# Dividing attention outputs in the layout that transfers give them, and column tiles in the first layer's attentions of a two-layer decoder

## The chip, the cores and the metric

One core of a Trainium2 chip runs the whole program. The metric is the device time of one execution in microseconds (us); the kernel before takes 3,220.12 us, the median of three runs (3,219.56 to 3,221.94).

## The reference

A decoder of two layers on one sequence of 2,048 tokens, width 256, float32, with a context of 1,601 rows. In each layer: self attention, then cross attention to the context, then a feed-forward block, each with a residual and a layer norm. Cut to the steps that matter here:

```python
# layer 0: self attention, 8 heads of 32, windows: |query - key| <= 64
# layer 0: cross attention, 16 heads of 16, causal against the 1601 context rows
scores = jnp.einsum('bhqd,bhkd->bhqk', Q, K) / np.sqrt(HEAD_DIM)
causal = jnp.tril(jnp.ones((SQ, SKV), bool))
# layer 1: self attention over 2048 keys, cross attention over 1601 keys, 16 heads of 16, unmasked
p = jax.nn.softmax(scores, axis=-1)
o = jnp.einsum('bhqk,bhkd->bhqd', p, v)
x = layernorm(keep * x + o @ Wo + bo)
```

(A sketch of the reference's lines; keep is 1 or 2.) The feed-forward blocks, dense with GELU, with low-rank experts, and with eight routed experts, are not touched.

## The kernel before

Queries go in chunks of 512 (QC), keys in tiles of 128, heads in groups of four (GH). A *pair* is one key tile against one chunk for the four heads of a group; the stages below are chains of pairs. For a pair TensorE computes the scores with the keys on the partitions into the banks `ps_s` (`scores`), ScalarE takes two exponentials of 128x1024 out of them into `prob`, and TensorE multiplies by the values (`times_v`), with four heads side by side in tiles of 32 columns of the array, into the bank `ps_o`. The value rows hold a 1 after a head's 16 columns, so row 32j+16 of `ps_o` is the softmax's denominator of head j, below the 16 output rows 32j to 32j+15.

The maxima for the softmax come from a second set of products, with queries on the partitions (`Maxima.product` and `StepMaxima.product`), each of up to 128x512. VectorE reduces each (`reduce`, L684 and L1292); the negative maxima of a step are turned and sent by a DMA into an extra row of the query stack (`send`). These products run ahead of the pairs that use them, and are woven between the scores and the value products at four places of a pair. They share a ring of three banks `ps_m` with every other small product of the stage. `BankRing` and `Plan.set_ring` write the order of use down; `bank_free` makes TensorE wait until the user three places before has been read.

*First layer* (`attend`, once for the band attention, "a0", and once for the causal cross attention, "x0"). Four groups of heads; inside a group four chunks. A band group has 2, 2, 2, 2 pairs (two heads wide, 32 pairs in all), a cross group 4, 8, 12, 13 (148 in all). The last group has no maxima of a next group to compute, so its last 15 pairs have no max products. Scores and max products use all 128 columns of the array (L801, L806, L663), and the masks are added by products with a 128x128 identity (L794, L811, L670). After a chunk ScalarE copies `ps_o` to `o_raw`, TensorE turns it with four 128x128 transposes (L859), and VectorE divides.

*Second layer* (`decoder_attention`). Self attention (a1, 16 key tiles) and cross attention (x1, 13 key tiles) are one chain, written out by `Plan`: 32 *steps* of (attention, chunk, group), 256 + 208 = 464 pairs, chunks outermost, all products of scores and maxima already in four column tiles of 32 (L1470, L1279). A step has 64 max products of up to 512 keys, four or five in each pair, and ends with:
- `copy_o`, ScalarE: `ps_o` to `o_raw` after the first exponentials of the next step; it waits for the turn of the step before (L1594).
- `turn_out`, TensorE: four float32 transposes into a ring bank, at the end of the third pair of the next step (L1498).
- `normalise`, VectorE: a reciprocal of the 128x16 denominators and a 128x256 product into `o_tok` (L1715, L1717).

After the four steps of a chunk, `close_chunks` places, one query tile of 128 to a pair: `turn_tokens` (two transposes, L1508), `copy_tokens` (ScalarE, L1611), `out_product` (L1521), `add_product` (VectorE: residual and statistics), then the root, the scaling, and the transposes back (`turn_normed`). The next cross attention's projections (`unit`, `v`) stand in the same ring. SyncE's queue has, in the order of pairs: the send of maxima, the loads of the step three later (`load`: twelve DMAs, when the scores of a step are done, for the first max products of that later step, eight pairs on in the cross attention and eleven in the self attention), and stores. TensorE, VectorE and ScalarE each take their instructions strictly in the written order.

Of the kernel before, what the change touches and what calls it, by code (L numbers as in the profile page):

```python
# [30 lines left out]
P = 128  # L31
# [7 lines left out]
SH = 16  # L39
NSH = D // SH  # L40
# [588 lines left out]
class Maxima:  # L629
# [17 lines left out]
    def product(self, pe, g, entry, bank, s_product):  # L647
# [12 lines left out]
        for half in range(at.halves):  # L660
            rows = ROW_MASK + 1 if half == 0 else ROWS_SPLIT
            j = at.halves * h + half
            mm = pe.matmul(out, q_st[0:rows, slot, j, t * P:(t + 1) * P], k_st[0:rows, slot, j, k:k + w],  # L663
                           start=(half == 0), stop=(half == at.halves - 1 and not masked))
        if masked:
# [4 lines left out]
            mm = pe.matmul(out, cst["ident_bf"][:, :], m, start=False, stop=True)  # L670
# [29 lines left out]
def attend(nc, at, name, v_tok, parts_q, parts_k, o_tok, stacks, maxima, s_load, closing, cst, behind):  # L700
# [10 lines left out]
    with ExitStack() as ctx:  # L711
# [72 lines left out]
        def _(pe):  # L784
            def scores(g, c, k, kt, u, un, between):
# [3 lines left out]
                for hh in range(2):  # L789
                    h = 2 * u + hh  # L790
                    if at.kind == "band":
                        t = QT * c + 2 * kt
                        edge = 1 if t == 0 else 2 if t + 2 == NT else 0
                        pe.matmul(bank[:, hh, :], cst["ident_bf"][:, :], cst["band_k"][:, edge, :], start=True,  # L794
                                  stop=True)
                        for n, (lo, hi, q0) in enumerate(BAND_PARTS):
                            key, qs = at.key_start(t + n), t * P + q0
                            for half in range(HALVES):
                                rows = ROW_MAX + 1 if half == 0 else ROWS_SPLIT
                                j = HALVES * h + half  # L800
                                mm = pe.matmul(bank[:, hh, lo:hi], k_st[0:rows, bass.ds(slot(g), 1), j, key:key + P],  # L801
                                               q_st[0:rows, bass.ds(slot(g), 1), j, qs:qs + hi - lo],
                                               start=False, stop=True, skip_group_check=True)
                    else:
                        q0 = at.first_query(c, kt)
                        mm = pe.matmul(bank[:, hh, q0:QC],  # L806
                                       k_st[0:ROW_MAX + 1, bass.ds(slot(g), 1), h, kt * P:(kt + 1) * P],
                                       q_st[0:ROW_MAX + 1, bass.ds(slot(g), 1), h, c * QC + q0:(c + 1) * QC],
                                       start=True, stop=True)
                        if at.kind == "causal" and kt >= QT * c:  # L810
                            mm = pe.matmul(bank[:, hh, q0:q0 + P], cst["ident_bf"][:, :], cst["causal_k"][:, :],  # L811
                                           start=False, stop=True, skip_group_check=True)
# [283 lines left out]
class Plan:  # L1096
# [11 lines left out]
    TURN_AT = 2  # L1108

    def __init__(self, segments):  # L1110
# [3 lines left out]
        for s, (si, c, g) in enumerate(self.steps):  # L1114
# [5 lines left out]
        self.out_at = [self.first[s + 1] + (self.TURN_AT if s + 1 < len(self.steps) else 1)  # L1120
                       for s in range(len(self.steps))]
# [1582 lines left out]
```

## Time and profile before

| | before |
|---|---|
| median of three runs | 3,220.12 us |
| profiled execution | 3,225.91 us |
| its span, first to last instruction | 3,224.2 us |
| mean granted TensorE clock | 0.936 |
| busy: TensorE / VectorE / ScalarE / GpSimd | 2,839 / 2,067 / 1,569 / 224 us |

The stages in the profiled execution, from the span's start: band attention with its projection to some 270 us, cross attention 545 to 950, second layer's attentions 1,345 to 2,760, routed experts to the end. In a row of a window the columns are the stretch, its length, and for each engine the busy time and the number of instructions, then the granted clock (1.00 is 2.4 GHz, 0.50 is 1.2 GHz), the share of the DMA engines and GB/s. In a row of groups: line, engine, operation, out<-in, shapes, count, then busy us, mean ns of one, and the idle time ahead of them with what ended it. In a row of the timeline: start, length, engine, line, operation, count of merged instructions, and idle time before in brackets. Matmuls overlap in the pipeline, so their pace is read from the starts, not from the lengths. "97*32" is a product with 97 rows and 32 columns of the array.

### The profile page before, as it was taken

How to read it: one execution, taken by the hardware profiler on the slowest of the kernel's cores; microseconds unless marked ns; L12 is line 12 of the kernel's file. 1: busy time of each engine (PE TensorE's matmuls, PEld its weight loads, DVE VectorE, ACT ScalarE, POOL GpSimd, SP SyncE). 2: the span in 40 equal slices, each digit the busy share in tenths (PEclk: the TensorE clock that was granted, in tenths of full speed). 3: DMA queues.
4: the chain of work that ended last, by engine and by line, in shares of the span. 5: the costliest groups of instructions: out<-in, count | busy, mean ns of one | idle time of the engine just before them, and what ended most of it. 6: DMA issues, size and time to landing. Idle time of an engine off the chain costs nothing. (4 is left out here: it accounts for less than half of the span.)

```text
span 3224.2 us, 68849 instructions
## 1 busy us (share of the span) xinstructions
PE 2839.3 (88%) x27534; PEld 1379.9 (43%) x27535; DVE 2066.7 (64%) x4240; ACT 1569.2 (49%) x2122; POOL 223.7 (7%) x295
## 2 busy tenths in 40 slices
PE   6677987999996997799999999999999999379992
PEld 3455552333334454134434344443433333246661
DVE  4335137888765225778989898988998995312224
ACT  2223222655663222256777776776676768123331
POOL 2001201000001001210000000000000000210003
PEclk9788997999998998699999999999999999589996
DMA  5422023011000002412122112111121110711112
GB/s 158 106 46 79 14 80 99 1 37 37 1 1 14 24 0 86 121 42 60 33 61 51 36 51 55 49 34 50 43 58 44 44 44 2 253 43 33 33 33 87
DMA packets 112813, 172.51 MB, mean 54 GB/s; under 512 B 17882, under 2 KB 88427, under 8 KB 112147
## 3 DMA queue, kind: packets, MB, share of 16 engines
q1 hardware_dynamic: 109460, 160.11, 17.6%
q0 software_dynamic: 3072, 8.39, 0.8%
q8 instruction: 208, 3.41, 0.4%
q14 instruction: 73, 0.60, 0.1%
HBM read 127.63 MB, written 40.51 MB: 52 GB/s over the span
## 5 line engine op out<-in xcount | busy, mean ns | idle before, releaser
L1292 DVE TENSOR_REDUCE d_part_max<-d_ps_m 128x1 f32<-128x512 f32 (+1 forms) x1964 | 1128.1, 631 | 92.0 <-PE d_ps_m L1279 55.9
L1601 ACT ACTIVATE d_prob<-d_ps_s 128x1024 f32<-128x1024 f32 x928 | 898.8, 1021 | 346.9 <-PE d_ps_s L1470 340.2
L1279 PE MATMUL d_ps_m<-k_st,q_st 97*32 97x512 bf16 (+1 forms) x5296 | 481.2, 362 | 20.0 <-DVE d_part_max L1292 16.5
L1470 PE MATMUL d_ps_s<-q_st,k_st 98*32 98x512 bf16 x5104 | 441.4, 382 | 9.8 <-ACT d_prob L1601 8.4
L684 DVE TENSOR_REDUCE x_part_max<-x_att_ps_m 128x1 f32<-128x512 f32 (+2 forms) x578 | 311.2, 587 | 72.4 <-PE x_att_ps_m L663 32.3
L924 ACT ACTIVATE x_att_prob<-x_att_ps_s 128x1024 f32<-128x1024 f32 (+3 forms) x296 | 259.3, 919 | 161.7 <-PE x_att_ps_s L806 94.4
L1488 PE MATMUL d_ps_o<-d_prob,a_values 128*32 128x512 f32 x2048 | 267.5, 596 | 0.0
L1279 PEld LDWEIGHTS d_ps_m<-k_st,q_st 97*32 97x32 bf16 x5296 | 143.2, 96 | 273.0 <-DVE d_part_max L1292 128.5
L1279 PE MATMUL d_ps_m<-q_st 97*32 97x512 bf16 (+1 forms) x2560 | 232.5, 362 | 2.2 <-DVE d_part_max L1292 0.4
L1470 PEld LDWEIGHTS d_ps_s<-q_st,k_st 98*32 98x32 bf16 x5104 | 138.3, 97 | 194.9 <-issue 82.9
L1488 PE MATMUL d_ps_o<-d_prob,x_values 128*32 128x512 f32 x1664 | 215.5, 593 | 0.4 <-ACT d_prob L1601 0.4
L1470 PE MATMUL d_ps_s<-q_st 98*32 98x512 bf16 x2320 | 200.7, 380 | 2.6 <-ACT d_prob L1601 2.6
L663 PE MATMUL x_att_ps_m<-k_st,q_st 97*128 97x512 bf16 (+2 forms) x578 | 194.1, 345 | 2.6 <-DVE x_part_max L684 1.2
L806 PE MATMUL x_att_ps_s<-q_st,k_st 98*128 98x512 bf16 (+3 forms) x592 | 186.0, 357 | 8.0 <-DMA q_st<-x_neg_row 4.0
L2454 ACT ACTIVATE l1f_h_cols<-l1f_ps_t,l_b 128x128 f32<-128x128 f32 x312 | 84.7, 382 | 140.5 <-PE l1f_ps_t L2412 140.5
L2420 PE MATMUL l1f_ps_y<-l_w,l1f_h_cols 128*128 x624 | 146.0, 388 | 2.2 <-ACT l1f_h_cols L2454 2.2
L2401 PE MATMUL l1f_ps_h<-l_w,l1f_x_cols 128*128 x312 | 143.5, 603 | 1.3 <-ACT l1f_x_cols L2445 0.7
L838 PE MATMUL x_att_ps_o<-x_att_prob,v_grp 128*32 128x512 f32 (+3 forms) x1184 | 142.3, 553 | 0.4 <-ACT x_att_prob L924 0.4
L2499 DVE COPY l1f_h_rows<-l1f_ps_h 128x512 f32<-128x512 f32 x78 | 54.0, 692 | 127.3 <-PE l1f_ps_h L2401 127.3
L2420 PEld LDWEIGHTS l1f_ps_y<-l_w,l1f_h_cols 128*128 128x128 f32 x624 | 116.6, 192 | 20.7 <-issue 2.9
L1279 PEld LDWEIGHTS d_ps_m<-q_st 97*32 97x32 bf16 x2560 | 69.2, 95 | 123.2 <-DVE d_part_max L1292 53.8
L663 PEld LDWEIGHTS x_att_ps_m<-k_st,q_st 97*128 97x128 bf16 x578 | 55.2, 97 | 144.0 <-DVE x_part_max L684 110.0
(326 smaller groups left out, 3252.2 us busy)
## 6 DMA issues: line engine op xcount, KB each, us to landing
k_st<-parts_k SPq DMA_DIRECT2D x90, 256.0 KB, 5.7
k_st<-parts_k SPq DMA_DIRECT2D x90, 208.0 KB, 4.8
l_w<-in_l_w SPq DMA_DIRECT2D x16, 1024.0 KB, 11.7
q_st<-parts_q SPq DMA_DIRECT2D x48, 256.0 KB, 4.9
q_st<-parts_q SPq DMA_DIRECT2D x192, 64.0 KB
q_st<-parts_k SPq DMA_DIRECT2D x30, 256.0 KB
q_st<-parts_k SPq DMA_DIRECT2D x30, 208.0 KB
parts_q<-a_proj_parts SPq DMA_DIRECT2D x16, 384.0 KB, 2.5
```

The source lines that it names most:

```text
L663: mm = pe.matmul(out, q_st[0:rows, slot, j, t * P:(t + 1) * P], k_st[0:rows, slot, j, k:k + w], start=(half == 0), stop=(half == at.halves ...
L684: dve.tensor_reduce(self.part[:, h * QT + a, i:i + 1], bank[:, 0:w], AX.X, ALU.max).then_inc(s_read, 1)
L806: mm = pe.matmul(bank[:, hh, q0:QC], k_st[0:ROW_MAX + 1, bass.ds(slot(g), 1), h, kt * P:(kt + 1) * P], q_st[0:ROW_MAX + 1, bass.ds(slot(g) ...
L838: mm = pe.matmul(ps_o[32 * j:32 * j + 32, q0:QC], v_grp[:, kt, j, :], prob[:, k % 2, j, q0:QC], start=(i == 0), stop=(i == n - 1), skip_gr ...
L924: act.activation(prob[:, k % 2, 2 * u:2 * u + 2, q0:QC], bank[:, :, q0:QC], ACT.Exp, scale=scale).then_inc(s_prob, 1)
L1279: mm = pe.matmul(bank[q:q + COLUMNS, 0:w], self.query(s, h, ROW_MASK + 1, a * P + q, COLUMNS), self.key(s, h, ROW_MASK + 1, k, w), start=T ...
L1292: dve.tensor_reduce(self.part[:, h * QT + a, i:i + 1], bank[:, 0:w], AX.X, ALU.max).then_inc(s_read, 1)
L1470: mm = pe.matmul(ps_s[u][k:k + COLUMNS, hh, :], maxima.key(s, h, ROW_MAX + 1, kt * P + k, COLUMNS), maxima.query(s, h, ROW_MAX + 1, 0, QC) ...
L1488: mm = pe.matmul(ps_o[32 * j:32 * j + 32, :], value_block(segments[si].values, kt, g * GH + j), prob[:, p % 2, j, :], start=(i == 0), stop ...
L1601: act.activation(prob[:, p % 2, 2 * u:2 * u + 2, :], ps_s[u][:, :, :], ACT.Exp, scale=scale).then_inc(s_prob, 1)
L2401: mm = pe.matmul(ps_h[hh][:, :], x_cols[:, m, :], w1_sb[:, bass.ds(e, 1), m, hh * QC:(hh + 1) * QC], start=(m == 0), stop=(m == DT - 1))
L2420: mm = pe.matmul(ps_y[:, 0:D], h_cols[:, f, :], w2_sb[:, bass.ds(e, 1), f, :], start=(f == 0), stop=(f == FT - 1))
```

## The change

*Second layer.* `turn_out`, `turn_tokens` and `copy_tokens` go, and `o_tok`. SyncE gets `gather(s)`: when `copy_o` of step s is done, eight DMAs from `o_raw` to other partitions: for each of the four heads its 16 output rows into their rows of `o_fm`, and its denominator row, repeated to 16 rows, into `den`. Both are then as `out_product` wants them: 128 rows of (head, dimension), 512 queries. The gather stands in SyncE's order ahead of the load of the same pair. After every second step the half (128 rows) is complete, and VectorE's `normalise` takes the reciprocal of `den`, 128x512, in place, and multiplies, 128x512, in place; it stands after the reductions of the fourth pair of the next step (`GATHERED_AT` 3; it was after the third). `copy_o` waits for the gather of the step before. The tasks that close a chunk move one pair in relation to `normalise`, so `out_product` stands where it stood.

*First layer.* Every product of scores, maxima and masks is issued as four, for 32 output rows each, in the array's four column tiles.

```diff
@@ Maxima.product (first layer)
-            mm = pe.matmul(out, q_st[0:rows, slot, j, t * P:(t + 1) * P], k_st[0:rows, slot, j, k:k + w],
-                           start=(half == 0), stop=(half == at.halves - 1 and not masked))
+            for q in range(0, P, COLUMNS):
+                start = t * P + q
+                mm = pe.matmul(out[q:q + COLUMNS, :], q_st[0:rows, slot, j, start:start + COLUMNS],
+                               k_st[0:rows, slot, j, k:k + w], start=(half == 0),
+                               stop=(half == at.halves - 1 and not masked), skip_group_check=True)
...
-            mm = pe.matmul(out, cst["ident_bf"][:, :], m, start=False, stop=True)
+            for q in range(0, P, COLUMNS):
+                mm = pe.matmul(out[q:q + COLUMNS, :], cst["ident_bf"][:, q:q + COLUMNS], m, start=False, stop=True,
+                               skip_group_check=True)
@@ attend: scores, the same in four products of 32 columns: band mask, band parts, causal scores, causal mask
+                        for q in range(0, P, COLUMNS):
+                            key = kt * P + q
+                            mm = pe.matmul(bank[q:q + COLUMNS, hh, q0:QC],
+                                           k_st[0:ROW_MAX + 1, bass.ds(slot(g), 1), h, key:key + COLUMNS],
+                                           q_st[0:ROW_MAX + 1, bass.ds(slot(g), 1), h, c * QC + q0:(c + 1) * QC],
+                                           start=True, stop=True, skip_group_check=True)
@@ Plan
-    TURN_AT = 2
+    GATHERED_AT = 3
...
-            start = self.out_at[NG * k + NG - 1]
+            start = self.gathered_at[NG * k + NG - 1]
             for a in range(QT):
-                self.tasks[start + 1 + a].append(("turn", k, a))
-                self.tasks[start + 2 + a].append(("prod", k, a))
+                self.tasks[start + 1 + a].append(("prod", k, a))
@@ decoder_attention, sync
+            def gather(s):
+                k, g = s // NG, s % NG
+                sp.wait_ge(s_ocopy, s + 1)
+                if k >= 1:
+                    sp.wait_ge(s_norm, halves_done(s) - DT + 1)
+                if k >= 2:
+                    sp.wait_ge(s_prod, QT * (k - 1))
+                for j in range(GH):
+                    first = (g % (NG // DT) * GH + j) * SH
+                    rows, m = slice(first, first + SH), g // (NG // DT)
+                    sp.dma_start(den[rows, m, :], o_raw[32 * j + SH:32 * j + SH + 1, :]
+                                 .rearrange("p (o n) -> p o n", o=1).to_broadcast((1, SH, QC))).then_inc(s_gather, 16)
+                    sp.dma_start(o_fm[rows, k % 2, m, :], o_raw[32 * j:32 * j + SH, :]).then_inc(s_gather, 16)
...
+                for s in range(len(plan.steps)):
+                    if plan.first[s + 1] == p:
+                        gather(s)
                 for s in range(2, len(plan.steps)):
                     if plan.first[s - 2] == p:
                         load(s)
@@ decoder_attention, tensor: turn_out and turn_tokens go
-                pe.wait_ge(s_ofm, n + 1)
+                pe.wait_ge(s_norm, DT * (k + 1))
@@ decoder_attention, scalar: copy_tokens goes
                 act.wait_ge(s_pv, plan.first[s + 1])
                 if s > 0:
-                    act.wait_ge(s_turn, s)
+                    act.wait_ge(s_gather, 16 * 2 * GH * s)
@@ decoder_attention, vector: normalise, called after every second step
+                half = halves_done(s)
+                k, m = half // DT, half % DT
+                dve.wait_ge(s_gather, 16 * 2 * GH * (s + 1))
+                dve.reciprocal(den[:, m, :], den[:, m, :]).then_inc(s_inv_den, 1)
+                dve.wait_ge(s_inv_den, half + 1)
+                dve.tensor_tensor(o_fm[:, k % 2, m, :], o_fm[:, k % 2, m, :], den[:, m, :],
+                                  ALU.mult).then_inc(s_norm, 1)
```

## Rows read from the trace of the kernel before

**Rows 1.** Busy time by window: first layer's cross attention, second layer's self attention.
```profile
core 0: us, PE busy (x) PEld busy (x) DVE busy (x) ACT busy (x) POOL busy (x), PEclk, DMA share, GB/s
...
560.00:880.00 320.00, 314.67 (x2102) 118.37 (x2104) 258.86 (x510) 194.03 (x225) 2.02 (x4) 1.00 0.08 20
...
1440.00:2100.00 660.00, 650.25 (x9150) 274.74 (x9146) 597.41 (x1028) 466.96 (x512) 15.77 (x23) 1.00 0.19 49
```

**Rows 2.** Costliest groups of the page: the second layer's reductions.
```profile
L1292 DVE TENSOR_REDUCE d_part_max<-d_ps_m 128x1 f32<-128x512 f32 (+1 forms) x1964 | 1128.1, 631 | 92.0 <-PE d_ps_m L1279 55.9
```

**Rows 3.** Timeline of TensorE in the second layer, all products in column tiles.
```profile
1766.15 0.39 PE L1279 MATMUL d_ps_m<-k_st,q_st 97*32 97x512 bf16 x4
1766.37 1.03 PE L1488 MATMUL d_ps_o<-d_prob,a_values 128*32 128x512 f32 x8
1767.23 0.39 PE L1279 MATMUL d_ps_m<-k_st,q_st 97*32 97x512 bf16 x4
...
1768.52 0.38 PE L1508 MATMUL d_ps_m<-ident,d_o_tok 128*128 128x128 f32 x2
1768.83 0.40 PE L1470 MATMUL d_ps_s<-q_st 98*32 98x512 bf16 x4
```

**Rows 4.** Timeline of TensorE in the first layer's cross attention.
```profile
702.93 0.39 PE L663 MATMUL x_att_ps_m<-k_st,q_st 97*128 97x512 bf16 x1
703.25 1.06 PE L838 MATMUL x_att_ps_o<-x_att_prob,v_grp 128*32 128x512 f32 x8
704.25 0.39 PE L663 MATMUL x_att_ps_m<-k_st,q_st 97*128 97x512 bf16 x1
```

**Rows 5.** Busy time by window: the band attention.
```profile
120.00:150.00 30.00, 29.99 (x382) 22.31 (x380) 14.92 (x42) 9.78 (x12) 1.22 (x2) 0.97 0.04 9
```

**Rows 6.** Timeline of TensorE in the second layer around a turn of raw outputs.
```profile
1760.84 0.39 PE L1279 MATMUL d_ps_m<-k_st,q_st 97*32 97x512 bf16 x4
...
1761.16 0.66 PE L1498 MATMUL d_ps_m<-ident,d_o_raw 128*128 128x128 f32 x4
...
1761.75 0.40 PE L1470 MATMUL d_ps_s<-q_st 98*32 98x512 bf16 x4
```

**Rows 7.** VectorE groups: reciprocals (the second by min/median/max) and the division's product.
```profile
L235 DVE RECIPROCAL f_rn_inv<-f_rn_std 128x4 f32<-128x4 f32 x4 | 0.6, 154 | 1.5 <-ACT f_rn_std L229 1.5
...
L235 DVE RECIPROCAL f_rn_inv<-f_rn_std x4: 145/145/179, 397.2 to 448.6; 128x4 f32<-128x4 f32 x4
...
L2134 DVE RECIPROCAL l0f_val<-l_sums 128x16 f32<-128x16 f32 x1 | 0.3, 253 | 5.1 <-PEq L1909 5.1
...
L1717 DVE TENSOR_TENSOR d_o_tok<-d_ps_m,d_inv_den 128x256 f32<-128x256 f32 x32 | 13.6, 425 | 1.1
```

**Rows 8.** VectorE group: a 128x512 float32 operation on two SBUF tiles.
```profile
L2158 DVE TENSOR_TENSOR l0f_h<-l0f_h_two 128x512 f32<-128x512 f32 x32 | 22.2, 692 | 112.5 <-ACT l0f_h_two L2120 112.5
```

**Rows 9.** Timeline of VectorE: the reduction of the product that starts at 1767.23.
```profile
1767.67 0.69 DVE L1292 TENSOR_REDUCE d_part_max<-d_ps_m 128x1 f32<-128x512 f32 x1 [0.22 <-PE d_ps_m L1279]
```

**Rows 10.** Busy time by window: a stop of TensorE in the first layer and after it.
```profile
1208.40:1212.20 3.80, 0.00 (x0) 0.00 (x0) 2.64 (x8) 1.19 (x3) 0.00 (x0) 0.76 0.00 0
1212.40:1217.20 4.80, 4.80 (x13) 3.90 (x14) 0.84 (x3) 0.38 (x1) 0.00 (x0) 0.50 0.01 3
```

**Rows 11.** A step's load: issues (timeline), a window after it, its first reader (timeline).
```profile
2527.33 0.59 SPq L1257 DMA_DIRECT2D k_st<-parts_k  x1
2527.97 0.59 SPq L1260 DMA_DIRECT2D q_st<-parts_q  x1
...
2537.30:2551.00 13.70, 13.66 (x226) 5.28 (x228) 12.91 (x27) 9.52 (x10) 0.00 (x0) 1.00 0.01 2
...
2551.07 0.60 PE L1279 MATMUL d_ps_m<-k_st,q_st 97*32 97x512 bf16 x8
```

**Rows 12.** Timeline: the second layer's last copy of raw outputs and first output product after it.
```profile
2744.76 0.60 ACT L1594 ACTIVATE d_o_raw<-d_ps_o 128x512 f32<-128x512 f32 x1 [1.19 <-PE d_ps_o L1488]
...
2747.79 1.13 PE L1521 MATMUL d_ps_m<-d_wo,d_o_fm 128*128 128x256 f32 x4 [0.47 <-ACT d_o_fm L1611]
```

More of the change, by code:

```diff
@@ L793, in scores @@
                         edge = 1 if t == 0 else 2 if t + 2 == NT else 0
-                        pe.matmul(bank[:, hh, :], cst["ident_bf"][:, :], cst["band_k"][:, edge, :], start=True,
-                                  stop=True)
+                        for q in range(0, P, COLUMNS):
+                            pe.matmul(bank[q:q + COLUMNS, hh, :], cst["ident_bf"][:, q:q + COLUMNS],
+                                      cst["band_k"][:, edge, :], start=True, stop=True, skip_group_check=True)
                         for n, (lo, hi, q0) in enumerate(BAND_PARTS):
@@ L800, in scores @@
                                 j = HALVES * h + half
-                                mm = pe.matmul(bank[:, hh, lo:hi], k_st[0:rows, bass.ds(slot(g), 1), j, key:key + P],
-                                               q_st[0:rows, bass.ds(slot(g), 1), j, qs:qs + hi - lo],
-                                               start=False, stop=True, skip_group_check=True)
+                                for q in range(0, P, COLUMNS):
+                                    mm = pe.matmul(bank[q:q + COLUMNS, hh, lo:hi],
+                                                   k_st[0:rows, bass.ds(slot(g), 1), j, key + q:key + q + COLUMNS],
+                                                   q_st[0:rows, bass.ds(slot(g), 1), j, qs:qs + hi - lo],
+                                                   start=False, stop=True, skip_group_check=True)
                     else:
                         q0 = at.first_query(c, kt)
[L806 to L809, printed above, removed]
+                        for q in range(0, P, COLUMNS):
+                            key = kt * P + q
[3 more added lines that the diff above has]
+                                           start=True, stop=True, skip_group_check=True)
                         if at.kind == "causal" and kt >= QT * c:
-                            mm = pe.matmul(bank[:, hh, q0:q0 + P], cst["ident_bf"][:, :], cst["causal_k"][:, :],
-                                           start=False, stop=True, skip_group_check=True)
+                            for q in range(0, P, COLUMNS):
+                                mm = pe.matmul(bank[q:q + COLUMNS, hh, q0:q0 + P], cst["ident_bf"][:, q:q + COLUMNS],
+                                               cst["causal_k"][:, :], start=False, stop=True, skip_group_check=True)
                     if hh == 0:
@@ L1119, in __init__ @@
         self.chunks = [(si, c) for si in range(len(segments)) for c in range(NQ)]
-        self.out_at = [self.first[s + 1] + (self.TURN_AT if s + 1 < len(self.steps) else 1)
-                       for s in range(len(self.steps))]
+        self.gathered_at = [self.first[s + 1] + (self.GATHERED_AT if s + 1 < len(self.steps) else 0)
+                            for s in range(len(self.steps))]
         self.place_entries()
@@ L1205, in set_ring @@
                 self.order += [("max", x) for place in self.places[p] for x in place]
-            self.order += [("out", s) for s in range(len(self.steps)) if self.out_at[s] == p]
-            self.order += [task for task in self.tasks[p] if task[0] in ("turn", "prod", "fm", "unit", "v")]
+            self.order += [task for task in self.tasks[p] if task[0] in ("prod", "fm", "unit", "v")]
         self.index = {step: r for r, step in enumerate(self.order)}
@@ L1571, in _ @@
                     maxima_products(plan.places[p][3])
-                for s in range(len(plan.steps)):
-                    if plan.out_at[s] == p:
-                        turn_out(s)
                 for task in plan.tasks[p]:
-                    if task[0] == "turn":
-                        turn_tokens(task)
-                    elif task[0] == "prod":
+                    if task[0] == "prod":
                         out_product(task)
@@ L1773, in _ @@
                 for s in range(len(plan.steps)):
-                    if plan.out_at[s] == p:
+                    if plan.gathered_at[s] == p and (s + 1) % (NG // DT) == 0:
                         normalise(s)
```

76 lines of the change are left out of this document (17 added, 59 removed).

## The prediction

> **What bounds the kernel now.** I read the views in this order: the busy time by stage, the costliest groups, then TensorE's order of time inside a pair of key tiles, then the moments where another engine lets it wait. The second layer's attentions take some 1,400 us of the 3,224. There TensorE is busy 650 of 660 us and VectorE 597 of 660 (0.905) [rows 1]; ScalarE is further off. But the four max products of a pair feed four reductions of 0.63 us each [rows 2], 2.5 us of VectorE in a pair of some 2.7 us, and only three banks lie between the two engines. So TensorE sets the pace, VectorE is 0.1 behind it, and a long instruction on VectorE has little room. In the first layer's cross attention it is the same picture: TensorE 315 of 320 us, VectorE 259 (0.81) [rows 1].
>
> **Column tiles in the first layer.** Nothing is added to the array's work if four tiles run side by side: a 97x512 product of four 32-column tiles starts 0.22 us before the next instruction group [rows 3], and so does a 128-column one [rows 4]. What goes is the change of form around the products with the values, which were in 32-column tiles already. With 128-column products before them they start 0.32 us after the last product instead of 0.22, and what follows starts 1.00 us after them [rows 4]; in the second layer, all in tiles, the same two steps are 0.22 and 0.86 us [rows 3]. That is 0.24 us for each pair. Cross attention has 37 pairs in each of 4 groups, 148; the last 15 of them have no max products and go by ScalarE's two exponentials, so 133 x 0.24 = 32 us. Against it, 15 turns of raw outputs, plain 128-column transposes, now stand between tiles and cost two changes of 0.1 us each: 3 us back. VectorE rises from 0.81 to about 0.88 and takes a little of it; I take 25 us. The band attention has 32 pairs of the same kind, 32 x 0.2 - 15 x 0.2 = 3.4 us; the two projections, whose max products ahead now change form around 15 bursts, give back some 1.4. Sum of this part: -27 us. Its bounds: -35 (all of it), and on the other side the band attention. It now issues 762 matmuls and weight loads in 30 us, 25 per us [rows 5]; its 50 matmuls of a pair become 128, with as many loads, some 58 per us at the same pace, and no row shows that TensorE's queue can be fed so fast. If it could be fed only at 40 per us, a pair of 256 would take 6.4 us instead of 4.2, 32 x 2.2 = +70 us. I take the hidden case, since in the second layer eight such instructions begin and end inside a 0.22 us slot [rows 3].
>
> The Trainium skill speaks against this part in one point ("TensorEngine Tiling (Array Packing)", Restrictions: column tiling excludes fast weight load) and for it in another (Key Properties: a change of the tiling mode drains the engine). The rows show the second with 0.1 to 0.14 us a change, and no cost of the first where 512 columns follow. By the first alone the part would be worth nothing.
>
> **What TensorE loses in the second layer.** A turn of raw outputs: the max product before it starts at 1760.84 and the scores after it at 1761.75, 0.91 us where 0.22 is normal [rows 6], so 0.69 us each; 31 of 32 lie beside pairs: 21.4 us. A token turn: 1768.52 to 1768.83 is 0.31 us, of which 0.1 is the change of form that the output product before it would pay anyway [rows 3], three times in a chunk; the first one stands alone and costs 0.4. That is 1.03 us a chunk, seven chunks beside pairs: 7.2 us. Sum with the 21.4 us: -29 us, all on the path. ScalarE's token copies are not on it, and their end is worth nothing. The output products stay.
>
> **What VectorE gets.** It loses 31 x (0.25 + 0.42) us, reciprocals of 128x16 and products of 128x256 [rows 7]. It gets, once for every two steps, a reciprocal of 128x512 and a product of 128x512. The product is 0.69 us by its like [rows 8]. No row shows so wide a reciprocal. Those of 128x4 take 154 ns in the mean (145 to 179) and that of 128x16 takes 253 [rows 7], 8.3 ns for each further element, where simple operations add 1.0 (425 ns for 256, 692 for 512) [rows 7, 8]. So 0.25 + 496 x 0.0083 = 4.4 us. Bounds: 3.3 us with the highest 128x4 time (6.2 ns an element), 4.7 with the lowest (9.0), and 0.8 us if its cost per element fell to that of simple operations. Step by step the pair is then a block of 5.1 us on VectorE, inside the order of reductions, at the end of the fourth pair of a step.
>
> The Trainium skill ("VectorE: DVE Perf Modes", First, the fixed hardware budget) says that the reciprocal runs with a repeat count of 8; as an estimate with the page's 0.96 GHz that is 8.3 ns an element, 4.3 us for 512, and the sum would be 2 us lower.
>
> **Who waits for the block.** VectorE's next reductions, and through the three banks TensorE, whose queue then holds everything: max product, scores, values. A product starts at 1767.23, its reduction starts at 1767.67 and takes 0.69 [rows 3, 9]: the bank is free 1.13 us after the product's start, and it is wanted again three products later, 3 x 0.66 = 1.98. The lead is 0.85 us. So TensorE stands still for 5.1 - 0.85 = 4.25 us at each block. Sixteen blocks, the last one after all pairs: 15 x 4.25 = +64 us. VectorE's load as a whole does not forbid it: +76 - 21 = +55 us on some 1,300 at 0.905.
>
> After a stop comes a second loss. When TensorE stood still from 1208.4 to 1212.2 (3.8 us), the granted clock was 0.76 in that stretch and 0.50 (the 1.2 GHz level) over the next 4.8 us of full work [rows 10]. Half speed for 4.8 us loses 2.4. The same microseconds let VectorE work off the three full banks, which otherwise are paid by later instructions. I take both together as 2.2 us a block, 15 x 2.2 = +33; bounds 0 and 4 us each.
>
> **The transfers.** Each step puts eight DMAs on SyncE's queue ahead of the next loads: 0.64 us from issue to issue [rows 11], 5.1 us, after the copy of the raw outputs, about 4.6 us behind the start of the first pair. The load of a step therefore begins 9.7 us later. The load that begins at 2527.33 has landed by 2537.3, after which the DMA share is 0.01, and its first reader starts at 2551.07 [rows 11]: 13.8 us of margin, 4 us left. Nothing. The gathered rows themselves are there some 7 us after the copy (5.1, and under 2 to land), while VectorE reaches its place 8 us after it. Nothing again, by one microsecond. The row of maxima is sent eight or more pairs later and is past the loads by then. The cover gone, each late us costs one on VectorE inside the block.
>
> **The end of the stage** has no cover. Before, the copy starts at 2744.76 and the first output product at 2747.79, 3.0 us [rows 12]. After: copy 0.6, issues 5.1, landing 1.5, block 5.1 = 12.3. So +9 us.
>
> **Sum.** -27 - 29 + 64 + 33 + 9 = +50 us. The profiled execution took 3,225.9 us (span 3,224.2), 5.8 us above the median of 3,220.1; 3,275.9 against the first is 3,270 against the median.
>
> **The rivals.** (a) The mechanism that I forecast, 3,270. (b) The same stops, but the clock stays up and the banks are worked off in slack: without the 33 us, 3,237. It decides where the stop is too short or falls in so that the clock isn't lowered. Against it, the stop of 3.8 us [rows 10] is shorter than those forecast. (c) Faster: the wide reciprocal is cheap. Its place is the block, its price 0.8 us instead of 4.4; the block is 1.5 us, the stop 0.6, and 15 of them 9 us: -27 - 29 + 9 + 9 = -38, 3,182. It decides from a block under some 3 us on. Against it stands the slope between 128x4 and 128x16. (d) The band attention is starved of instructions, 16 to 70 us on top of (a): 3,286 to 3,340. (e) The issues take as long as those of the first layer's loads or the rows land later, so that VectorE waits at its place: 1.4 us a block, 3,291. If the tiles of part one gained nothing, (a) would read 3,297.
>
> **Chances.** (a) 0.62, (b) 0.12, (c) 0.09, (d) 0.11, (e) 0.06. The range goes from 3,215 (the lower slope: block 4.0, stops 3.15 x 15 = 47 us, no loss after them, sum 0, and a little more from the first part) to 3,330 (stops of 5 us, 75, and losses of 4, 60: -27 - 29 + 75 + 60 + 9 = +88, 3,308, and part of (d)). A measurement of this kernel tells 0.2%, 6.4 us, from no change. Faster by more than that: (c) and the edge of (b), 0.10; within it 0.06; slower 0.84.
>
> **What would show it.** In the profile after: a RECIPROCAL of 128x512 x16 near 4.4 us; idle time of TensorE before max products or scores, ended by VectorE, near 60 us; the granted clock below 1.00 in the second layer's attentions, in some fifteen places; cross attention (560 to 880 here) shorter by a fourteenth; no idle time on loads of keys. The prediction is wrong if the reciprocal is under 2 us, or if TensorE is not stopped by it.

## The result and the profile after

The changed kernel takes 3,256.9 us (median; 3,251.9 to 3,264.4), the kernel before in the same round 3,219.8: ratio 1.0117, 95% interval 1.0099 to 1.0134, or +37 us. The profiled execution took 3,264.4 us (span 3,262.7), +38.5 us against the profiled execution of before. The columns of all fences are those of the groups of rows above.

The first layer is shorter. Timeline of TensorE in the changed kernel's cross attention; the last two lines are the same place in the second and in the third of its four groups of heads, the first scores of the group's last chunk:

```profile
707.27 0.39 PE L666 MATMUL x_att_ps_m<-k_st,q_st 97*32 97x512 bf16 x4
707.49 1.03 PE L850 MATMUL x_att_ps_o<-x_att_prob,v_grp 128*32 128x512 f32 x8
708.35 0.39 PE L666 MATMUL x_att_ps_m<-k_st,q_st 97*32 97x512 bf16 x4
...
717.33 0.40 PE L817 MATMUL x_att_ps_s<-q_st,k_st 98*32 98x512 bf16 x4 [1.44 <-DMA q_st<-x_neg_row]
...
822.50 0.40 PE L817 MATMUL x_att_ps_s<-q_st,k_st 98*32 98x512 bf16 x4 [1.44 <-DMA q_st<-x_neg_row]
```

The two steps around the products with the values, 0.32 and 1.00 us in [rows 4], are 0.22 and 0.86. From one group to the next it is 105.17 us. The same two lines of the kernel before:

```profile
727.67 0.39 PE L806 MATMUL x_att_ps_s<-q_st,k_st 98*128 98x512 bf16 x1 [0.75 <-DMA q_st<-x_neg_row]
...
838.70 0.39 PE L806 MATMUL x_att_ps_s<-q_st,k_st 98*128 98x512 bf16 x1 [0.75 <-DMA q_st<-x_neg_row]
```

That is 111.03 us, so 5.86 us from this group to the next. The fourth group, whose last 15 pairs have no max products, gains only 2.5. From the first scores to the last product with the values the cross attention takes 409.5 us instead of 431.3, so 21.9 less. And the band attention's instructions do get through, 1,860 of them in 30 us where [rows 5] have 762 (window of the changed kernel):

```profile
116.00:146.00 30.00, 29.38 (x928) 25.03 (x932) 14.36 (x41) 8.42 (x10) 0.00 (x0) 0.92 0.02 4
```

The second layer gives more than that back. Groups of VectorE, then its timeline around one of the sixteen blocks, with TensorE and SyncE's queue, then three windows around the same moment:

```profile
L1698 DVE RECIPROCAL d_den<-d_den 128x512 f32<-128x512 f32 x16 | 53.5, 3344 | 42.3 <-DMA d_o_fm<-d_o_raw 42.3
...
L1700 DVE TENSOR_TENSOR d_o_fm<-d_o_fm,d_den 128x512 f32<-128x512 f32 x16 | 11.1, 691 | 0.5
```

```profile
1867.44 3.34 DVE L1698 RECIPROCAL d_den<-d_den 128x512 f32<-128x512 f32 x1
...
1868.09 1.08 PE L1513 MATMUL d_ps_o<-d_prob,a_values 128*32 128x512 f32 x8
...
1870.82 0.69 DVE L1700 TENSOR_TENSOR d_o_fm<-d_o_fm,d_den 128x512 f32<-128x512 f32 x1
...
1871.43 1.88 DVE L1302 TENSOR_REDUCE d_part_max<-d_ps_m 128x1 f32<-128x512 f32 x3
...
1872.17 0.62 PE L1289 MATMUL d_ps_m<-q_st 97*32 97x512 bf16 x4 [2.99 <-DVE d_part_max L1302]
```

```profile
1868.00:1869.17 1.17, 1.17 (x16) 0.21 (x7) 1.17 (x1) 1.17 (x2) 0.00 (x0) 1.00 0.91 238
1869.17:1872.17 3.00, 0.01 (x3) 0.01 (x2) 2.97 (x4) 0.26 (x1) 0.00 (x0) 0.92 0.59 167
1872.17:1879.00 6.83, 6.83 (x64) 2.29 (x68) 4.67 (x8) 2.09 (x3) 0.00 (x0) 0.54 0.42 111
```

VectorE is busy without a gap; TensorE finishes what its three banks and two buffers allow and then stands still for 2.99 us until the first reduction behind the block gives a bank back. Behind the stop the granted clock is 0.54 for 6.8 us, in the main the lower level of 1.2 GHz. The fifteen stops beside pairs are 3.72, then six of 2.99 to 3.00, then eight of 3.18 us: 47.1 us. A stretch at the lower level follows each of them, 6.8 us long behind eight and 3.4 behind seven, 78 us together. In the list of waits the entry "max product waits for the reduction" carries them:

```profile
PE d_ps_m L1289 <- DVE d_part_max L1302: 67.3, 37, 7.7
```

The same entry of the kernel before:

```profile
PE d_ps_m L1279 <- DVE d_part_max L1292: 16.9, 14, 6.9
```

One chunk of queries of the second layer's self attention (from one start of a chunk's scores to the next; 2,596 matmul records in the kernels with the new division) is the yardstick for all that follows. Before, with a chunk of the cross attention in the second line, and after:

```profile
1603.02:1790.02 187.00, 184.01 (x2621) 78.33 (x2622) 171.39 (x294) 134.25 (x148) 4.44 (x6) 1.00 0.19 48
2328.85:2484.62 155.77, 152.37 (x2325) 61.60 (x2325) 142.45 (x290) 109.02 (x120) 0.00 (x0) 1.00 0.16 45
```

```profile
1597.26:1792.05 194.79, 185.91 (x2596) 76.07 (x2596) 176.81 (x290) 132.95 (x144) 4.43 (x6) 0.97 0.23 52
```

A chunk has two blocks and is 7.8 us longer. Its granted clock of 0.97 is three stretches of 3.4 us at the lower level, 5.1 us lost. Two of them are behind the blocks; the third follows a stop of 1.43 us at the chunk's start, for ScalarE's exponentials. The kernel before has that stop too, in three places, and behind one of them its clock is also at the lower level for 3.4 us.

At the end of the stage (timeline of the changed kernel; before: [rows 12]):

```profile
2787.99 0.60 ACT L1594 ACTIVATE d_o_raw<-d_ps_o 128x512 f32<-128x512 f32 x1 [1.19 <-PE d_ps_o L1513]
...
2788.61 0.52 SPq L1432 DMA_DIRECT2D d_den<-d_o_raw  x1
...
2792.97 0.59 SPq L1434 DMA_DIRECT2D d_o_fm<-d_o_raw  x1
...
2795.37 3.35 DVE L1698 RECIPROCAL d_den<-d_den 128x512 f32<-128x512 f32 x1 [42.33 <-DMA d_o_fm<-d_o_raw]
...
2799.50 2.08 PE L1526 MATMUL d_ps_m<-d_wo,d_o_fm 128*128 128x256 f32 x4 [11.58 <-DVE d_o_fm L1700]
```

From the copy to the first output product 11.5 us instead of 3.0. This 42.33 us is also the whole of what VectorE ever waited for the gathered rows (42.3 in the group above): beside pairs they were always there.

### The profile page after: what moved, and what is told of

It is laid out like the page before. It is cut to its first block and busy times, and to the rows that moved or that the text cites. A ratio compares the mean times of both kernels' runs of the same rounds, so it can differ in the third digit from the quotient of the medians.

```text
span 3262.7 us, 83440 instructions
## 1 busy us (share of the span) xinstructions
PE 2813.5 (86%) x34782; PEld 1418.2 (43%) x34783; DVE 2113.4 (65%) x4208; ACT 1556.9 (48%) x2090; POOL 223.9 (7%) x295
## 5 line engine op out<-in xcount | busy, mean ns | idle before, releaser
L1289 PE MATMUL d_ps_m<-k_st,q_st 97*32 97x512 bf16 (+1 forms) x5296 | 493.7, 369 | 53.8 <-DVE d_part_max L1302 50.6
L1495 PE MATMUL d_ps_s<-q_st,k_st 98*32 98x512 bf16 x5104 | 449.4, 389 | 9.6 <-ACT d_prob L1601 8.3
L666 PE MATMUL x_att_ps_m<-k_st,q_st 97*32 97x512 bf16 (+3 forms) x2312 | 203.6, 344 | 3.6 <-DVE x_part_max L690 2.9
L817 PE MATMUL x_att_ps_s<-q_st,k_st 98*32 98x512 bf16 (+3 forms) x2368 | 193.6, 359 | 11.4 <-DMA q_st<-x_neg_row 6.5
L690 DVE TENSOR_REDUCE a_part_max<-a_att_ps_m 128x1 f32<-128x256 f32 (+1 forms) x102 | 41.5, 415 | 99.6 <-PE a_att_ps_m L675 91.9
```

The costliest lines, as they stand in the source:

```text
L666: mm = pe.matmul(out[q:q + COLUMNS, :], q_st[0:rows, slot, j, start:start + COLUMNS], k_st[0:rows, slot, j, k:k + w], start=(half == 0), s ...
L690: dve.tensor_reduce(self.part[:, h * QT + a, i:i + 1], bank[:, 0:w], AX.X, ALU.max).then_inc(s_read, 1)
L817: mm = pe.matmul(bank[q:q + COLUMNS, hh, q0:QC], k_st[0:ROW_MAX + 1, bass.ds(slot(g), 1), h, key:key + COLUMNS], q_st[0:ROW_MAX + 1, bass. ...
L1289: mm = pe.matmul(bank[q:q + COLUMNS, 0:w], self.query(s, h, ROW_MASK + 1, a * P + q, COLUMNS), self.key(s, h, ROW_MASK + 1, k, w), start=T ...
L1495: mm = pe.matmul(ps_s[u][k:k + COLUMNS, hh, :], maxima.key(s, h, ROW_MAX + 1, kt * P + k, COLUMNS), maxima.query(s, h, ROW_MAX + 1, 0, QC) ...
```

## The experiments

My theory A: the length of the block on VectorE is the cost, by TensorE's stop and by what the stop does to the clock. Against it stand the added transfers and queue entries (B), and VectorE's total load, however it is cut (D).

**The two halves of the change alone.** The kernel before with the column tiles only:

```
-            mm = pe.matmul(out, q_st[0:rows, slot, j, t * P:(t + 1) * P], k_st[0:rows, slot, j, k:k + w],
+            for q in range(0, P, COLUMNS):
+                start = t * P + q
+                mm = pe.matmul(out[q:q + COLUMNS, :], q_st[0:rows, slot, j, start:start + COLUMNS],
```

> The kernel before with the column tiles of the first layer alone; its division stays with the tokens on the partitions. If the two halves of the change are independent, as the prediction sums them, this is 24 to 27 us below the kernel before, about 3195 us (ratio 0.992), with the cross attention's stretch (560 to 880 us of the kernel before) some 22 us shorter and the band some 3 us shorter. Rival: the gain seen in those stretches in the changed kernel is only a shift of where the clock is granted, and the columns alone give within 10 us of the kernel before (3210 to 3220 us).

Measured: 3,197.4 us, ratio 0.9941 (0.9924 to 0.9957), -20 us. The other half, with 128-column products kept in the first layer:

> The kernel before with the new division alone; the first layer's attentions keep their full-width products. Theory A (the 4.0 us block of reciprocal and product on VectorE stops TensorE for 3.1 us at each of 15 places, and TensorE then works at half clock or through a backlog for some 2.5 us more): 3220 + 61, about 3281 us, ratio 1.019. Rival (the two halves interact: the transfers or the clock of one undo the other): outside 3270 to 3292 us.

Measured: 3,275.3 us, ratio 1.0179 (1.0162 to 1.0196), +58 us. The halves add up, -20 + 58 = +38, to the +37 of the whole. So the column tiles are a gain that the change hides, and the loss is all in the division.

**Is it the block's length?** Only the reciprocal is replaced, by a copy of the same size; this kernel leaves the division out, and multiplies by the denominators instead:

```
-                dve.reciprocal(den[:, m, :], den[:, m, :]).then_inc(s_inv_den, 1)
+                dve.tensor_copy(den[:, m, :], den[:, m, :]).then_inc(s_inv_den, 1)
```

> The changed kernel with the wide reciprocal of the denominators replaced by a copy of the same size, so that the numerators are multiplied by the denominator itself; the division is the part changed, and all transfers, waits and places stay. A copy of 128x512 float32 should be 0.3 to 0.7 us where the reciprocal was 3.34, so the block is 1.0 to 1.4 us. Theory A (the length of the block on VectorE is the cost): the stops shrink from 47 us to 0 to 8, the half clock after them goes with them, the end of the stage loses 3 us; 3257 less 70 to 80, 3178 to 3188 us. Rival B (the loss comes from the added transfers, their issues on SyncE and the waits on them, whatever the block's length): within 20 us of the changed kernel, 3237 to 3257. Rival C (stops as in A, but the after-effects are not theirs, clock lost for another reason): 3257 - 47 - 3, about 3207 us.

Measured: 3,177.1 us, ratio 0.9876 (0.9859 to 0.9892). Its copies, and a chunk of the self and of the cross attention:

```profile
L1698 DVE COPY d_den<-d_den 128x512 f32<-128x512 f32 x16 | 6.7, 420 | 42.6 <-DMA d_o_fm<-d_o_raw 42.6
...
1577.64:1762.04 184.40, 181.21 (x2596) 79.25 (x2596) 170.44 (x290) 132.74 (x144) 4.43 (x6) 1.00 0.25 55
2292.12:2445.65 153.53, 149.15 (x2300) 59.13 (x2300) 141.78 (x286) 107.49 (x116) 0.00 (x0) 1.00 0.22 53
```

The block is 0.42 + 0.69 us, and 80 us are gone with all transfers in their places: B falls. The chunk also gives the worth of TensorE's removed work: busy 181.21 us against 184.01 before, -2.8 a chunk (in the cross attention's chunks 149.15 against 152.37, -3.2), some 24 us in eight.

**The same work in pieces.** Four pieces of 128 queries at four successive pairs:

```
+                width = QC // plan.PIECES
+                q = slice(i * width, (i + 1) * width)
-                dve.reciprocal(den[:, m, :], den[:, m, :]).then_inc(s_inv_den, 1)
+                dve.reciprocal(den[:, m, q], den[:, m, q]).then_inc(s_inv_den, 1)
```

> The changed kernel with the same reciprocal and product cut into four pieces of 128 queries at four consecutive pairs of heads, 0.83 + 0.2 to 0.3 us each (a quarter of the 3.34 and of the 0.69 plus a fixed part): the total on VectorE is the same or a little more, but no single block is longer than 1.2 us. Theory A: a block up to about 1 us is covered by the three score banks; stops of 0 to 0.3 us at 60 places, clock undisturbed, end of stage 9 us as now; 3257 - 47 - 38 + 0 to 18, about 3172 to 3190 us. Rival D (VectorE's total is what counts: it is 92 per cent busy in the stage and TensorE waits for its maxima): the 40 us of added work return as waits, 3215 to 3250 us.

Measured: 3,227.4 us, ratio 1.0028 (1.0018 to 1.0038): 30 us better than the whole block, where theory A asked for 67 to 85: its expectation failed, and D's range of 3,215 to 3,250 holds. Its pieces and a chunk:

```profile
L1702 DVE RECIPROCAL d_den<-d_den 128x128 f32<-128x128 f32 x64 | 60.3, 942 | 42.5 <-DMA d_o_fm<-d_o_raw 42.3
L1704 DVE TENSOR_TENSOR d_o_fm<-d_o_fm,d_den 128x128 f32<-128x128 f32 x64 | 18.7, 292 | 2.2
...
1582.53:1772.42 189.89, 183.81 (x2596) 78.53 (x2596) 177.00 (x302) 132.75 (x144) 4.43 (x6) 1.00 0.23 53
```

The granted clock is 1.00 again, and the chunk is 4.9 us shorter than after's. But it is 5.5 us longer than the copy's: the waits did not go, they were only spread. Theory A was incomplete, and two things were to be told apart: where the clock falls, and why short blocks still cost.

Two pieces, two pairs apart:

> The changed kernel with the wide reciprocal and product cut in two pieces of 256 queries, two pairs of heads apart. By the run with four pieces (942 + 292 ns each for 128 columns) a piece is 1.75 + 0.42 = 2.2 us, so a stop is 1.2 to 1.4 us at 30 places, 36 to 42 us in all instead of 47. What it asks is whether the clock falls after a stop of this length. Theory A1 (a stop of 1.3 us leaves the clock at full speed, as the waits of 0.5 us in the four pieces did): per block 2.4 to 2.8 us as there, 3225 to 3235 us, granted clock 1.00 through the stage. Theory A2 (it falls after these too): 30 stops with some 2 us behind each, 3257 to 3290 us, granted clock 0.97 or below.

Measured: 3,241.0 us, ratio 1.0077 (1.006 to 1.0093), between A1 and A2. The profile shows both. First its reciprocals and a chunk of the self attention; then two chunks of the cross attention with the same instructions; then windows around one block of the second of them:

```profile
L1702 DVE RECIPROCAL d_den<-d_den 128x256 f32<-128x256 f32 x32 | 55.7, 1741 | 42.4 <-DMA d_o_fm<-d_o_raw 42.4
...
1586.51:1776.10 189.59, 181.95 (x2596) 78.53 (x2596) 176.34 (x294) 132.76 (x144) 4.43 (x6) 1.00 0.24 53
...
2327.37:2487.93 160.56, 150.96 (x2300) 59.54 (x2300) 147.87 (x290) 107.63 (x116) 0.00 (x0) 0.99 0.21 50
2487.93:2651.84 163.91, 154.17 (x2300) 60.42 (x2300) 148.38 (x290) 107.69 (x116) 0.00 (x0) 0.97 0.20 49
...
2547.90:2551.10 3.20, 3.20 (x28) 0.88 (x24) 1.76 (x4) 1.52 (x2) 0.00 (x0) 0.50 0.49 156
2551.30:2554.50 3.20, 1.44 (x32) 0.53 (x24) 3.17 (x5) 1.94 (x2) 0.00 (x0) 1.00 0.00 0
2554.70:2557.90 3.20, 3.20 (x36) 1.14 (x32) 2.19 (x5) 0.20 (x1) 0.00 (x0) 0.50 0.03 5
```

In the self attention the stops of 0.8 to 1.25 us leave the clock at 1.00, and the chunk is as long as with four pieces. In the cross attention the stops are 1.31 us and up to 2.1, and the clock falls behind some of them; their length alone doesn't sort them, since behind the longest, 2.10 us, the clock stayed at 1.00. The two chunks of 160.56 and 163.91 us are the cleanest price of the clock in this study: same instructions, mean clock 0.99 and 0.97, and the second is 3.35 us longer, 3.21 of them in TensorE's busy time (154.17 against 150.96). The first holds 3.4 us at the lower level and the second 10.2; half of the difference is 3.4 us.

Four pieces, three pairs apart, to see whether VectorE can recover between them (the output products stand nine pairs later for it):

```
-                    if plan.gathered_at[s] + i * QT // plan.PIECES == p and (s + 1) % (NG // DT) == 0:
+                    if plan.gathered_at[s] + i * plan.SPACING == p and (s + 1) % (NG // DT) == 0:
```

> The four pieces again, but three pairs of heads apart instead of one, the products of the outputs moved behind them by nine pairs. At one piece per pair a pair lasted 3.58 us, its VectorE work (4 reduces of 0.62 and a piece of 1.17), where it lasts 2.9 without. With a piece on every third pair VectorE has 0.26 us to spare per pair (15.6 us idle of 187 in a chunk of before), 3.1 over the twelve, and the lead of some 0.9 us: of the block's 4.6 us some 0.6 return as waits instead of 2.45. Theory A with VectorE's rate as the second bound: 3227 less 15 x 1.85, about 3199 us (3190 to 3208). Rival D (the total of VectorE's work alone counts, not where it lies): no change, 3222 to 3232 us. Rival E (the 0.5 us waits have a fixed cause at each piece, such as the wait of the product for the reciprocal's semaphore): 3222 to 3232 as well, with waits of 0.5 us beside every piece still there.

Measured: 3,227.0 us, ratio 1.003 (1.0018 to 1.0043), nothing gained over four successive pairs; the expected 3,190 to 3,208 was missed. A chunk of the self attention, and then the timeline of VectorE, which says why:

```profile
1790.72:1980.73 190.01, 183.88 (x2596) 75.13 (x2596) 176.85 (x301) 132.65 (x144) 3.98 (x6) 1.00 0.22 53
...
1661.16 0.94 DVE L1703 RECIPROCAL d_den<-d_den 128x128 f32<-128x128 f32 x1
1662.13 0.29 DVE L1705 TENSOR_TENSOR d_o_fm<-d_o_fm,d_den 128x128 f32<-128x128 f32 x1
1662.34 7.36 DVE L1304 TENSOR_REDUCE d_part_max<-d_ps_m 128x1 f32<-128x512 f32 x12
1669.62 0.94 DVE L1703 RECIPROCAL d_den<-d_den 128x128 f32<-128x128 f32 x1
```

and so do the exponentials of two pairs in a row in the same kernel, ahead of the piece:

```profile
1658.60 1.94 ACT L1603 ACTIVATE d_prob<-d_ps_s 128x1024 f32<-128x1024 f32 x2 [0.67 <-PE d_ps_s L1497]
...
1661.21 1.94 ACT L1603 ACTIVATE d_prob<-d_ps_s 128x1024 f32<-128x1024 f32 x2 [0.67 <-PE d_ps_s L1497]
```

A pair takes TensorE 2.61 us. Its four reductions take VectorE 2.45, back to back. So only 0.16 us of VectorE are free in a pair, not the 0.26 that I had from the mean over a chunk; the rest of its idle time lies in other places. Three pairs give 0.48 us against a piece of 1.19, and from one piece to the next VectorE has no gap: 8.46 us where TensorE needs 7.83, 0.63 lost at a piece that follows another. That is rival D, within a run of pairs. Rival E falls: the product starts 0.03 us after its reciprocal ends, and in the chunk shown TensorE has no wait of 0.5 us or more behind any of the eight pieces.

**Less work instead of shorter pieces.** The denominators are inverted while they are still 4 rows of 512, laid out as 128x16, and spread over the partitions afterwards; the product stands five pairs later than in the changed kernel:

```
+                sp.dma_start(narrow[:, s % 2, :],
+                             o_raw[SH:P:2 * SH, :].rearrange("j (q e) -> j q e", e=GH * QC // P)).then_inc(s_narrow, 16)
...
+                dve.reciprocal(narrow[:, s % 2, :], narrow[:, s % 2, :]).then_inc(s_inv_den, 1)
...
+                sp.dma_start(inv_rows[s % 2, :].rearrange("(p e) -> p e", p=P), narrow[:, s % 2, :]).then_inc(s_back, 16)
+                sp.wait_ge(s_back, 16 * (s + 1))
+                sp.dma_start(den[first:first + GH * SH, m, :], inv_rows[s % 2, :]
+                             .rearrange("(j o n) -> j o n", j=GH, o=1).to_broadcast((GH, SH, QC))).then_inc(s_wide, 16)
```

> The changed kernel with the reciprocal taken before the denominators are spread: a step's 4 rows of 512 denominators are moved by a transfer to 128x16, their reciprocal is 0.25 us for each of the 32 steps instead of 3.34 for each of the 16 halves, and goes through device memory back to 16 partitions a head; the product of 0.69 us stays, five pairs of heads later. VectorE gets 1.2 us per half instead of 4.0, no block above 0.7 us. Theory A: as with the copy in the reciprocal's place (3177 us), less the rest of that block, 3165 to 3182 us; the end of the stage pays two more transfers of 2 us and saves the 3.3 us. Rival B (the transfers, three more a step on SyncE and a wait there on the way through device memory, delay the loads of keys and queries): above 3190 us, with TensorE idle before its load of keys. Against the columns alone (3197 us) theory A says that the division on the channels pays 15 to 30 us once its reciprocal is narrow.

Measured: 3,181.3 us, ratio 0.9887 (0.9871 to 0.9904), 36 us under the kernel before and 16 under the columns alone. A chunk of the self and of the cross attention, the new reciprocal, and the end of the stage:

```profile
1590.63:1774.72 184.09, 180.83 (x2597) 83.15 (x2598) 169.67 (x291) 132.83 (x144) 4.44 (x6) 1.00 0.22 55
2306.76:2461.14 154.38, 149.00 (x2300) 59.04 (x2301) 141.53 (x288) 107.64 (x116) 0.00 (x0) 1.00 0.18 52
...
L1720 DVE RECIPROCAL d_narrow<-d_narrow 128x16 f32<-128x16 f32 x32 | 7.8, 243 | 37.3 <-DMA d_narrow<-d_o_raw 37.3
...
2707.01 0.25 DVE L1720 RECIPROCAL d_narrow<-d_narrow 128x16 f32<-128x16 f32 x1 [24.95 <-DMA d_narrow<-d_o_raw]
...
2713.38 0.69 DVE L1728 TENSOR_TENSOR d_o_fm<-d_o_fm,d_den 128x512 f32<-128x512 f32 x1 [6.11 <-DMA d_den<-d_inv_rows]
2714.13 2.50 PE L1549 MATMUL d_ps_m<-d_wo,d_o_fm 128*128 128x256 f32 x5 [9.69 <-DVE d_o_fm L1728]
```

Beside the self attention's pairs the way through device memory costs nothing (184.09 us a chunk against the copy's 184.40), and TensorE never waits for its load of keys, so rival B falls. A chunk of the cross attention is 0.85 us longer than the copy's, with stops of 0.64 us at each product. At the end of the stage 9.7 us of idle time instead of 11.6: of the 3.1 us that the short reciprocal saves there, the longer way takes 1.2 back.

Last, the remaining product on GpSimd (in this kernel the spreading transfer also waits for the one of the step before, no longer for the one two steps before):

```
-                dve.tensor_tensor(o_fm[:, k % 2, m, :], o_fm[:, k % 2, m, :], den[:, m, :],
+                pool.tensor_tensor(o_fm[:, k % 2, m, :], o_fm[:, k % 2, m, :], den[:, m, :],
```

> The kernel with the narrow reciprocal, and its remaining 128x512 product (0.68 us on VectorE, 16 of them) on GpSimd, which is 93 per cent idle. By GpSimd's sums of 128x256 in 0.79 us the product takes 1.5 us there, five pairs of heads before its first reader. Of the time taken off VectorE, 11 us, the spread pieces say that six to seven tenths came back as waits of TensorE: theory F (VectorE's total time is the second bound, at that rate) 3181 less 5 to 8 us, plus 0.8 at the end of the stage, 3173 to 3178 us, and the waits of 0.64 us once a chunk in the second half go. Theory G (a block under the lead of three banks costs nothing, so that its move gains nothing): 3180 to 3183 us. Theory H (GpSimd's work slows VectorE's reduces beside it): 3184 us or more, the reduces above 0.63 us beside the product.

Measured: 3,177.8 us, ratio 0.987 (0.9854 to 0.9887), the lowest of the kernels with the whole division, but its interval overlaps that of the run before it (0.9871 to 0.9904), so the medians settle nothing between F and G. Its chunks lean to F:

```profile
1591.85:1775.45 183.60, 180.48 (x2596) 77.82 (x2597) 168.82 (x289) 132.75 (x144) 7.00 (x8) 1.00 0.22 55
2305.29:2458.51 153.22, 149.04 (x2302) 59.20 (x2302) 140.42 (x286) 107.60 (x116) 2.55 (x2) 1.00 0.19 53
...
L1693 POOL TENSOR_TENSOR d_o_fm<-d_o_fm,d_den 128x512 f32<-128x512 f32 x16 | 20.5, 1283 | 954.8 <-DMA d_den<-d_inv_rows 954.8
```

With VectorE relieved of 1.4 us a chunk, the self attention's chunk is 0.5 us shorter and the cross attention's 1.2 (153.22 against 154.38): a single block of 0.69 us is covered by some two thirds in the one and hardly in the other. H is not supported: no chunk is longer, and VectorE's 39 reductions of 128x512 that ran beside these products took 685 ns in the mean, where all of this kernel took 684.

## Why the prediction was right

Forecast +50 us, measured +37, inside the range and on the forecast side, by rival (a). In the profiled executions the second layer's stage (first scores to last token turn) is 1,480.5 us against 1,413.3, +67.2 where I had -29 + 64 + 33 + 9 = +77. Before that stage the changed kernel is 17 us shorter (forecast 27), behind it 12 us (forecast 0). So the total came nearer to the forecast than some of its parts: an overestimate of 10 us in the stage and the 12 unforeseen ones stand against a gain in the first layer that is 10 us smaller. Term by term:

**Column tiles: right.** The cross attention is 21.9 us shorter, and 24.3 in the kernel with the columns alone, for the forecast 25; the columns alone are worth 20 us of the kernel's time (14 to 24), a little under the 27 of the sum. The band attention takes 62 instructions per us and is 4.4 us shorter (172.6 to 168.2, from first scores to last value product), so (d) falls. TensorE's time there was in the change of form, 0.1 and 0.14 us at each edge of the values' products.

The Trainium skill's restriction ("TensorEngine Tiling (Array Packing)", Restrictions: no fast weight load in column tiles) had no visible price here; its rule that a change of mode drains the engine (Key Properties) agrees with those 0.24 us a pair.

**TensorE's removed work: a little too high.** 24 us by busy time, 29 forecast.

**The block: right in kind, the size taken badly.** This is the step that carried most of the error. I drew a line through 154 ns for 4 columns and 253 for 16, 8.3 ns an element, and got 4.4 us; the highest of the 128x4 times gave 6.2 and 3.3 us, which I kept only as a bound. Measured: 243, 942, 1,741 and 3,344 ns for 16, 128, 256 and 512 columns, 6.25 ns an element and 0.14 us fixed. The four small reciprocals had not one size but a spread of 34 ns, a third of the difference to which I gave a slope. The same trace has other groups of 128x4 with means of 162 to 174 ns, which the same line would have turned into 7.6 to 6.6 ns an element. The block is 4.0 us, not 5.1, the stop 3.14 in the mean (forecast lead: 0.85, so 4.04 - 0.85 = 3.19), and fifteen of them 47 us, not 64.

The Trainium skill's repeat count of 8 ("VectorE: DVE Perf Modes", First, the fixed hardware budget) gave 8.3 ns an element as an estimate; four widths say 6.25, and the measurement decides.

**After the stop: right.** What is left of +67.2 after stops (+47.1), removed work (-24) and the end (+8.5) is 35.6 us, 2.4 at each stop; forecast 2.2. The trace's granted clock says what it is: a stretch at the lower level behind each of the fifteen stops, 78 us together, of which half, 39 us, is lost. The four pieces agree: with the clock at 1.00 the chunk is 4.9 us shorter, where half of the whole block's 10.2 us at the lower level is 5.1, and the kernel 30 us, though the waits remain. I had priced the backlog of the three banks together with the clock; the clock alone covers what is left over. Rival (b) falls.

**Transfers and end of stage: right.** No idle time on loads of keys, none on gathered rows but at the end; +8.5 us there for +9. Rival (e) falls.

**Rival (c), tested by the copy.** With a block of 1.1 us the kernel takes 3,177 (I had said 3,182 for 1.5, and had left the end of the stage at +9 there; with that block its own sum, 12.3 - 3.6 - 3.0, gives 5.7, and the total 3,179). The change loses for one instruction, which it made 32 times as wide.

**Where my picture was too simple.** The forecast took stop = block - 0.85 and would have called pieces of 1.2 us nearly free. They aren't: whole, in two, in four and in four spread pieces, the chunk of the self attention is 194.8, 189.6, 189.9 and 190.0 us against 184.1 with the narrow reciprocal. The first has 10.2 us at the lower level; without the 5.1 that they cost it is 189.7, and all four lie 5.5 to 5.9 us above it, for 8 to 10 us of reciprocals and products on VectorE in place of 2.3. The lead is there once, at the first piece; every later microsecond is paid but for 0.16 us a pair.

**Outside the second layer.** Before the second layer the changed kernel's profile shows 17 us gained where the columns alone show 26. That is the clock of this one execution: up to the second layer's first scores it has 245 us at the lower level, the columns alone 227, and half of that difference is 9. It was the slowest of the four executions (3,264.4; the others 3,251.9 to 3,259.1). The last tokens' stretch, behind the last product of the experts, is 56.2 us in the profile of before and 50.9 to 51.4 in every other profile, those with the old and those with the new division: 5 of the 12 us behind the stage belong to that one profile.

**Open.** The other 7 us are the expert stage's. From its first product to its last it takes 325.1 and 324.3 us in the two kernels with the old division and 317.7 to 318.9 in all eight with the new one, though no line of it changed; in the middle, in matching windows with the same 1,306 matmul records, 311.6 us for 317.1. At most some 2 us of it are the clock's (9.3 us at the lower level before, 5.0 to 7.7 in the eight). What causes the rest I can't say. It makes the total come out below the sum of the terms.

## What to carry to other kernels

Before moving an element-wise step to another layout, count its free-dimension length there: a division whose denominators are repeated over 16 partitions and stretched over 512 columns takes 3.34 us where two compact reciprocals take 0.25 each, and inverting before spreading keeps the layout's gain. When the engine that feeds the bottleneck is itself within 6% of it in the inner loop, cutting a long instruction into pieces saved only the clock loss here (3,227 us for 3,257, where leaving the work out gave 3,177), and the work must go away or go to an idle engine. Slack must be read in the inner loop, not as the stage's mean.

## What the runs showed of the hardware

- The clock fell to the lower level behind every one of the fifteen stops of 3.0 to 3.7 us, here and in the run with the division only. Over the second layer's attentions of all ten kernels it fell behind 13 of some 50 stops of 1.3 to 2.1 us (not behind the longest), and twice behind shorter ones: after one of 0.93 us in the run with spread pieces, and after 1.15 and 0.64 us close together in the run with two. Some 140 other stops of 0.4 to 1.25 us left it at full speed. A stop of 3 us so costs about 5.5 us, 3.1 of standing still and 2.4 behind it.
- With column tiles of 32 the instruction stream ran at 62 matmuls and weight loads per us with TensorE 98% busy.
- On GpSimd the product of 128x512 took 1.28 us, on VectorE 0.69, and VectorE's reductions beside it were not longer (685 ns for 684).
